# An attention and feed-forward block on one core: first transfer split, opening moments reordered, last root moved to GpSimd, new instruction orders

### What does this kernel compute?

```python
def attn(data, W1, b1, W2):
    sq = jnp.sum(data * data, axis=-1, keepdims=True)
    normed = data * jax.lax.rsqrt(jnp.maximum(sq, 1e-12))
    sim = jnp.einsum('bnd,bmd->bnm', normed, normed)
    counter = jnp.sum(jax.nn.relu(sim), axis=-1, keepdims=True)
    counter = jax.nn.softplus(counter @ W1 + b1)
    return jnp.concatenate([data, counter], axis=-1) @ W2

def ffn(x, ...):
    h = silu(tlin(x, w1_w, w1_s)) * tlin(x, w2_w, w2_s)
    h = gelu(tlin(h, h1_w, h1_s), approximate=False)
    h = gelu(tlin(h, h2_w, h2_s), approximate=False)
    return tlin(h, w3_w, w3_s)

x = x + layernorm(attn(layernorm(x)))
x = x + layernorm(ffn(layernorm(x)))
```

### What was edited?

Group 0 of x comes in two transfers of 128 KB, one on SyncE's queue and one on ScalarE's. The statistics of a group are split from the rest of `ln0`, and those of group 1 stand ahead of group 0's inverse root. ScalarE's rows of group 0 are split around group 1's root. The last group's first half takes its root as a power on GpSimd, and its result stands ahead of the second half's output step. The lists of ScalarE, PE, VectorE and GpSimd are reordered in many places; ScalarE loads one table more than before.

```diff
-            sync.dma_start(x[:, 0], x_dram[0]).then_inc(x_in[0], 16)
+            sync.dma_start(x[:, 0, 0:GT // 2], x_dram[0][:, 0:GT // 2]).then_inc(x_in[0], 16)
...
+            nc.scalar.dma_start(x[:, 0, GT // 2:GT], x_dram[0][:, GT // 2:GT]).then_inc(x0_rest_in, 16)
             nc.scalar.preload_act_table_set("sqrt_and_others")
             root(0)
-            n_rows(0)
+            n_rows(0, [0, 1])
             root(1)
+            n_rows(0, [2, 3])
             n_high(0)
...
             silu(1, [2])
             silu(1, [3])
-            nc.scalar.preload_act_table_set("natural_log_exp_and_others")
-            softplus_exp(3)
-            z_positive(3)
-            softplus_ln(3)
             nc.scalar.preload_act_table_set("gelu_and_others")
             gelu(0, 0, [0])
...
             gelu(0, 0, [3])
+            z_positive(3)
             gelu(0, 1, [0])
+            norm2(2)
             gelu(0, 1, [1])
             gelu(0, 1, [2])
+            nc.scalar.preload_act_table_set("natural_log_exp_and_others")
+            softplus_exp(3)
+            a_high(2)
+            softplus_ln(3)
+            nc.scalar.preload_act_table_set("gelu_and_others")
             gelu(0, 1, [3])
...
             nc.scalar.preload_act_table_set("sqrt_and_others")
-            last_root(0)
             last_root(1)
...
             keep_busy(WARM_UP)
+            keep_busy(1)
             n_transpose(0)
+            n_transpose(1)
             keep_busy(2)
-            n_transpose(1)
             sim_half(0, 0, 0)
-            keep_busy(1)
             sim_half(0, 0, 1)
...
+            def ln0_stats(g):
+                dve.wait_ge(x_in[g], 16)
+                for t in range(GT):
+                    if g == 0 and t == GT // 2:
+                        dve.wait_ge(x0_rest_in, 16)
+                    stats_step[g] = step(nc.vector.bn_stats(stats[:, 0, g % 2, t], x[:, g, t]))
...
+            ln0_stats(0)
             ln0(0)
+            ln0_stats(1)
             inverse_root(0)
             ln0(1)
             inverse_root(1)
             n_rows(1)
+            ln0_stats(2)
             n_low(0)
-            columns()
             n_low(1)
...
+            result(3, 0)
             ffn_out(3, 1)
             ffn_moments(3, 1)
-            result(3, 0)
             result(3, 1)
...
             rstd_pow(3, 2)
+            rstd_pow(3, 3, 0)
```

More of the change, by code:

```diff
@@ L100, in build @@
         pow0 = sb("pow0", [P, G, 2 * GT])
-        root3 = sb("root3", [P, GT])
+        root3 = sb("root3", [P, GT // 2])
         gq = sb("gq", [P, G, GT])
@@ L138, in build @@
         x_in = [sem(f"x_in{g}") for g in range(G)]
+        x0_rest_in = sem("x0_rest_in")
         ident_in, cols_in, aw_in, s3_in, up_in, h1_in, h2_in, w3_in = (
@@ L336, in row_length, with rstd_pow @@
                 nc.gpsimd.tensor_tensor(gq[:, g], gq[:, g], base0[:, g, 0:GT], ALU.mult).then_inc(gq_ready, 1)
-            def rstd_pow(n, g):
+            def rstd_pow(n, g, h=None):
                 pool.wait_ge(base_ready[n], g + 1)
-                nc.gpsimd.tensor_tensor(rstd[:, n - 1, g], base[:, n - 1, g], neg_half[:, 0:GT],
+                t = slice(tiles(h)[0], tiles(h)[-1] + 1)
+                nc.gpsimd.tensor_tensor(rstd[:, n - 1, g, t], base[:, n - 1, g, t], neg_half[:, t],
                                         ALU.pow).then_inc(rstd_ready[n], 1)
@@ L375, in _ @@
             row_length(1)
-            row_length(2)
-            row_length(3)
             rstd_pow(1, 0)
@@ L381, in _ @@
             rstd_pow(2, 1)
+            row_length(2)
             rstd_pow(1, 2)
+            rstd_pow(2, 2)
+            row_length(3)
+            shift(2)
             rstd_pow(1, 3)
-            rstd_pow(2, 2)
-            shift(2)
             rstd_pow(2, 3)
@@ L402, in last_root, with n_rows @@
                 t = slice(tiles(h)[0], tiles(h)[-1] + 1)
-                nc.scalar.activation(root3[:, t], base[:, 2, G - 1, t], ACT.Sqrt).then_inc(root3_ready, 1)
-            def n_rows(g):
+                nc.scalar.activation(root3[:], base[:, 2, G - 1, t], ACT.Sqrt).then_inc(root3_ready, 1)
+            def n_rows(g, ts):
                 act.wait_ge(shift0_ready, 1)
-                for t in range(GT):
+                for t in ts:
                     ins = nc.scalar.activation(nrm[:, g, t], x[:, g, t], ACT.Identity, bias=shift0[:, t:t + 1],
@@ L527, in _ @@
             relu_sums(0, [0])
-            weights_high(1)
+            attn_weights_high()
             root(2)
@@ L532, in _ @@
             relu_sums(0, [2])
-            weights_high(2)
+            weights_scaled(1)
             relu_sums(0, [3])
@@ L537, in _ @@
             z_size(0)
-            relu_sums(0, [5])
-            attn_weights_high()
-            n_high(3)
             nc.scalar.preload_act_table_set("natural_log_exp_and_others")
             softplus_exp(0)
+            relu_sums(0, [5])
+            n_high(3)
             relu_sums(0, [6])
+            softplus_ln(0)
+            z_positive(0)
             relu_sums(0, [7])
-            z_positive(0)
-            softplus_ln(0)
             relu_sums(1, [0])
             z_size(1)
-            relu_sums(1, [1])
             softplus_exp(1)
@@ L552, in _ @@
             softplus_ln(1)
+            relu_sums(1, [1])
             relu_sums(1, [2])
+            weights_high(1)
+            weights_high(2)
             relu_sums(1, [3])
-            weights_scaled(1)
             relu_sums(1, [4])
@@ L558, in _ @@
             softplus_exp(2)
+            z_positive(2)
             relu_sums(1, [5])
-            z_positive(2)
             relu_sums(1, [6])
+            a_high(0)
             softplus_ln(2)
-            a_high(0)
             relu_sums(1, [7])
@@ L567, in _ @@
             silu(0, [1])
-            weights_scaled(2)
             a_high(1)
+            z_size(3)
             silu(0, [2])
@@ L573, in _ @@
             up_hi(0, 1)
+            up_hi(0, 2)
             silu(1, [0])
-            up_hi(0, 2)
             silu(1, [1])
             up_hi(0, 3)
-            z_size(3)
+            up_hi(1, 0)
+            weights_scaled(2)
             silu(1, [2])
             silu(1, [3])
-            nc.scalar.preload_act_table_set("natural_log_exp_and_others")
-            softplus_exp(3)
-            z_positive(3)
-            softplus_ln(3)
             nc.scalar.preload_act_table_set("gelu_and_others")
             gelu(0, 0, [0])
+            up_hi(1, 1)
             gelu(0, 0, [1])
-            up_hi(1, 0)
-            up_hi(1, 1)
             up_hi(1, 2)
@@ L593, in _ @@
             gelu(0, 0, [3])
+            z_positive(3)
             gelu(0, 1, [0])
+            norm2(2)
             gelu(0, 1, [1])
             gelu(0, 1, [2])
+            nc.scalar.preload_act_table_set("natural_log_exp_and_others")
[3 more added lines that the diff above has]
+            nc.scalar.preload_act_table_set("gelu_and_others")
             gelu(0, 1, [3])
-            norm2(2)
             gelu(1, 0, [0])
+            silu(2, [0])
+            silu(2, [1])
             gelu(1, 0, [1])
-            a_high(2)
             gelu(1, 0, [2])
             gelu(1, 0, [3])
-            silu(2, [0])
             gelu(1, 1, [0])
-            silu(2, [1])
+            gelu(1, 1, [1])
             norm2(3)
-            gelu(1, 1, [1])
             silu(2, [2])
+            silu(2, [3])
             a_high(3)
-            silu(2, [3])
             up_hi(2, 0)
             up_hi(2, 1)
+            up_hi(2, 2)
             gelu(1, 1, [2])
-            up_hi(2, 2)
             gelu(1, 1, [3])
@@ L621, in _ @@
             silu(3, [2])
+            silu(3, [3])
             up_hi(3, 0)
             up_hi(3, 1)
-            silu(3, [3])
+            up_hi(3, 2)
             gelu(0, 2, [1])
-            up_hi(3, 2)
             gelu(0, 2, [2])
@@ L656, in n_transpose @@
                 if g == 0:
-                    pe.wait_ge(n_rows_act, 1)
+                    pe.wait_ge(n_rows_act, 2)
                 elif g < BG:
@@ L837, in ffn @@
             def ffn(general):
-                attn_data(2)
                 up(0, general, [0])
@@ L842, in ffn @@
                 a_transpose(1)
+                counter(3)
                 up(0, general, [2])
                 up(0, general, [3])
-                counter(3)
                 up(1, general, [0])
                 up(1, general, [1])
+                attn_counter(2)
                 up(1, general, [2])
@@ L850, in ffn @@
                 hidden(0, 0, general, [0])
-                attn_counter(2)
-                attn_data(3)
                 hidden(0, 0, general, [1])
-                attn_counter(3)
                 hidden(0, 0, general, [2])
@@ L859, in ffn @@
                 hidden(0, 1, general, [2])
+                a_transpose(2)
+                attn_data(3)
                 hidden(0, 1, general, [3])
                 hidden(1, 0, general, [0])
+                up(2, general, [0])
+                up(2, general, [1])
```

(121 more changed lines are left out.)

### Where does the old version spend its time?

One profiled execution on the slowest core, in us unless ns is written; L12 is line 12 of the kernel. 1 busy time (PEld: TensorE's weight loads), 2 busy tenths in 40 slices (PEclk: granted clock), 3 DMA queues, 4 the chain that ended last, 5 costly groups with the idle time before them and its releaser, 6 DMA issues.

```text
span 134.5 us, 2389 instructions
## 1 busy us (share of the span) xinstructions
PE 119.1 (89%) x741; PEld 63.1 (47%) x741; DVE 118.3 (88%) x383; ACT 107.8 (80%) x190; POOL 21.4 (16%) x40
## 2 busy tenths in 40 slices
PE   6999899997996789799999999999999999999700
PEld 2343364752653325454434448447444444778500
DVE  0889999989999999899999999899897999488780
ACT  3357999999999999998789779897688777747810
POOL 2000392004232000040270050000000250021000
PEclk9999999999999999999999999999999999999985
DMA  4899500000000000000000000000000002202001
GB/s 146 256 284 399 168 0 0 5 0 2 0 0 0 0 5 0 2 0 0 5 0 0 0 0 5 0 0 0 0 5 5 0 0 78 78 5 78 0 28 59
DMA packets 3757, 5.43 MB, mean 40 GB/s; under 512 B 416, under 2 KB 1824, under 8 KB 3744
## 3 DMA queue, kind: packets, MB, share of 16 engines
q1 hardware_dynamic: 3744, 5.25, 11.7%
HBM read 4.20 MB, written 1.05 MB: 39 GB/s over the span
## 4 chain that ended last, share of the span: by engine, by line
PE 47%; ACT 34%; DVE 9%; issue 7%; POOL 0%; DVEq 0%; ACTq 0%; POOLq 0%
PE ps_two L745 15%; PE ps_two L748 15%; ACT relu_sink L424 9%; PE ps_row L908 5%; ACT ho_hi L502 3%; ACT silu_f L490 3%; PE ps_up L745 3%; PE ps_up L748 3%; ACT gelu_f L517 2%; ACT z_abs L460 2%; DVE stats L966 2%; ACT z_pos L466 1%; ACT he_hi L513 1%; ACT z_abs L472 1%; PE ps_two L818 1%
## 5 line engine op out<-in xcount | busy, mean ns | idle before, releaser
L341 POOL TENSOR_TENSOR rstd<-base,neg_half 128x4 f32<-128x4 f32 x11 | 13.7, 1247 | 85.0 <-DVE base L976 85.0
L745 PE MATMUL ps_two<-he_hi,w_hi 128*128 128x512 f16 (+1 forms) x80 | 25.4, 336 | 0.6
L748 PE MATMUL ps_two<-he_lo,w_his 128*128 128x512 f16 (+1 forms) x80 | 25.4, 336 | 0.0
L748 PE MATMUL ps_two<-ho_lo,w_his 128*128 128x512 f16 x64 | 24.3, 379 | 0.0
L745 PE MATMUL ps_two<-ho_hi,w_hi 128*128 128x512 f16 x64 | 24.3, 379 | 0.0
L517 ACT ACTIVATE gelu_f<-ps_two,colk 128x512 f32<-128x512 f32 (+1 forms) x36 | 22.9, 636 | 0.0
L513 ACT ACTIVATE ho_hi<-ps_two,colk 128x512 f16<-128x512 f32 (+1 forms) x20 | 12.0, 600 | 6.3 <-PE ps_two L748 6.2
L424 ACT ACTIVATE relu_sink<-ps_up 128x1024 f32<-128x1024 f32 x16 | 16.4, 1032 | 0.7 <-PE ps_up L678 0.7
L513 ACT ACTIVATE he_hi<-ps_two,colk 128x512 f16<-128x512 f32 x16 | 11.0, 690 | 5.1 <-PE ps_two L748 5.0
L745 PE MATMUL ps_up<-a_hi,w_hi 128*128 128x512 f16 x32 | 12.1, 378 | 2.6 <-DVE gate_f L1095 1.3
L676 PE MATMUL ps_up<-n_hi 128*128 128x512 f16 x32 | 12.2, 382 | 2.0 <-ACT relu_sink L424 1.5
(11 more groups left out here) (132 smaller groups left out, 248.1 us busy)
## 6 DMA issues: line engine op xcount, KB each, us to landing
wf<-h_w SPq DMA_DIRECT2D x2, 1024.0 KB, 9.4
x<-data SPq DMA_DIRECT2D x4, 256.0 KB, 3.2
wf<-up_w SPq DMA_DIRECT2D x1, 512.0 KB, 5.7
out<-x SPq DMA_DIRECT2D x2, 256.0 KB, 2.0
out<-x SPq DMA_DIRECT2D x4, 128.0 KB, 1.7
wf<-w_w SPq DMA_DIRECT2D x1, 256.0 KB, 10.7
aw<-attn_w SPq DMA_DIRECT2D x1, 128.0 KB, 3.7
ident<-identity SPq DMA_DIRECT2D x1, 64.0 KB, 3.3
```

Source lines behind the costliest of these rows:

```text
L341: nc.gpsimd.tensor_tensor(rstd[:, n - 1, g], base[:, n - 1, g], neg_half[:, 0:GT], ALU.pow).then_inc(rstd_ready[n], 1)
L745: nc.tensor.matmul(dst, w_hi[:, w], hi, start=first, stop=False)
L748: return nc.tensor.matmul(dst, w_for_lo, lo, start=False, stop=last)
```

### How long did it take before?

| what | value |
|---|---|
| median of 3 runs | 136.36 us (136.33 to 136.47) |
| profiled execution, its own time | 136.29 us |
| its span | 134.5 us |
| PE busy | 119.1 us, 89% of the span |
| DVE (VectorE) busy | 118.3 us, 88% |
| ACT (ScalarE) busy | 107.8 us, 80% |
| POOL (GpSimd) busy | 21.4 us, 16% |
| chain that ended last | PE 47%, ACT 34%, DVE 9%, issue 7% |
| GpSimd power (L341), 11 times | 1247 ns mean |
| transfer of one group of x, 256 KB | 3.2 us median from issue to landing |

### What did the forecast say?

Bound by a VectorE and ScalarE chain in the first ten microseconds, ScalarE from 12 to about 60 us, then PE; 136.36 - 0.2 - 0.5 - 0.65 = 135.0 us, range 133.7 to 136.5.

### Faster or slower?

The edit saved 1.1% of the run time.

The changed kernel took 134.60 us in the median of four runs (134.40 to 134.66), against 136.42 us for the kernel before: a ratio of 0.9888, 95% interval 0.9845 to 0.9932. The profiled execution took 134.58 us, with a span of 132.8 us against 134.5.

A forecast was written before the change was run, and what follows sets the result against it.

The forecast's parts named there:

- the opening: First ten microseconds: group 1's statistics ahead of group 0's inverse root and a split first transfer, net gain 0.2 us.
- the middle: Stretch where ScalarE, then PE, is full: moving the last group's softplus wins back 0.5 us of PE's lost time.
- the end: Tail behind the last output product: loses the first half's pair and a reciprocal, some 0.65 us net.
- The end, VectorE's part: First half's pair, 0.61 us, moves into VectorE's 0.57 us wait ahead of the last output product, which absorbs nearly all.
- the new order takes the last group's softplus ... out of the full stretch: Softplus moves to where ScalarE has slack; gates and GELUs start some 2.5 us sooner, for one more 1.28 us table load.
- The named way to slower: Softplus block with its additional table load holds the GELUs until PE runs dry, losing about 2 us: 137.0 us; slower 0.18.
- The split transfer: At the kernel's start, half the first transfer should start the statistics about 0.3 us sooner.

### Why was the prediction right in its time and wrong in its terms?

Predicted were 135.0 us, in a range of 133.7 to 136.5; measured 134.60. The forecast summed three gains: 0.2 us in the opening, 0.5 us in the middle, 0.65 us at the end. Two of the three terms came out otherwise, in opposite directions. Up to the last output step 0.7 us of gain were forecast, and 0.63 us of loss came, a miss of 1.3 us; behind it 0.65 us were forecast and 2.33 came, a miss of 1.7 us the other way. That the time ended 0.4 us from the forecast is luck.

**The main cause.** The whole gain comes from the tail. With the tail part alone (power on GpSimd, first half's result moved forward) the kernel before took 133.92 us, 2.0% less; with everything but the tail it took 136.74 us, which is no gain (ratio 1.0015, 0.9997 to 1.0033). The tail works in two ways. In the changed kernel VectorE's work behind the last output step fell from 3.14 to 2.45 us, and the last store, which ends the kernel, landed in 1.7 us where it had taken 3.3; with the tail alone it was 2.46 us and again 1.7.

**The end, VectorE's part: right.** The prediction let the first half's pair vanish into VectorE's 0.57 us wait and took 0.65 us off the end. It measured 0.69 us off in the changed kernel and 0.70 us with the tail alone, where the output step started at 127.59 us against 127.61: the wait absorbed the pair whole. GpSimd's power took 0.80 us on two columns, not the 1.25 us of four, and was done in time (at 126.87 us, for a pair that starts at 127.59).

**The end, the store: not in the sum.** The prediction stopped at the last result and took the time from there to the end as fixed. It wasn't: it went from 3.75 to 2.11 us. In the kernel before, an instruction fetch that starts at 131.4 us takes 1.5 us of one DMA engine while the last store runs, and nine of that store's packets come only as the fetch ends. With the first half's result moved forward, its store meets an earlier fetch (128.8 us in the changed kernel) and lands in 3.2 us, unwaited for, and the last store runs clear of the next one. That fetch and late packets share an engine is inferred from their times, which agree in all six traces; no run moved a fetch alone. That the queue is not the cause was tested: with nothing changed in the kernel before but the last store moved to ScalarE's queue, this store took 3.3 us still, and the kernel 136.64 us. Nor is it that two stores run close together: two equal ones, 0.5 us apart at 123.2 and 123.7 us with no fetch near them, both landed in 1.7 us. The Trainium skill, page Runtime: NRT & Kernel Launch, section Instruction fetch mechanics, says that an engine's sequencer fetches its instructions in blocks of 16 KiB over a DMA queue of its own; the trace agrees, with 8 packets of 0.13 MB on the instruction queue q8, 16 KB each; a second instruction queue, q14, carries five of some 8 KB.

**The middle: wrong in sign.** The step that failed is "the new order takes the last group's softplus ... out of the full stretch", worth 0.5 us of PE's lost time. Its first half happened: ScalarE's table load ahead of the GELUs came 2.1 us sooner, where 2.5 were forecast, and PE had done 0.9 us more work at 60 us. But at 80 us it was 0.7 us behind. The term that should be a gain of 0.5 us measured a loss of 0.6 at the last output step, and that with the opening's gain in it. The change had put the row lengths of the last group, two small products, on GpSimd between the power and the shift of group 2, while ScalarE's list now wants that shift at 62.34 us. GpSimd delivered it at 63.84 us; ScalarE waited 1.54 us and PE then 1.09 and 0.79 us. With these row lengths moved ahead of group 2's powers, and nothing else, the changed kernel took 133.00 us, 1.6 us less, and its last output step came 0.92 us sooner than in the kernel before (126.69 against 127.61 us). So the opening and the new order together gave these 0.92 us, over the 0.7 us forecast, once GpSimd's list followed them.

**The named way to slower: half right.** The prediction feared that PE would run dry around the softplus block, because of its additional table load of 1.28 us. PE did run dry there, but mostly for the GpSimd step in front of the block. With that step moved and the table loads left as they are, PE's wait behind the block was 0.53 us, and the kernel was faster than the one before and the changed one.

**The opening: right size, one reason wrong.** 0.2 us were predicted, and the first ReLU starts 0.21 us sooner (11.59 against 11.80 us). With the second group's statistics put first, the first group's inverse root came 0.49 us later (0.6 forecast) and the second group's 0.29 us sooner (7.18 against 7.47 us; 0.4 forecast). The prediction left out that the column constants, which VectorE computed between the two low parts (9.56 to 10.2 us), were moved away too; how the 0.21 us divides was not separated. The split transfer, credited with 0.3 us, brought the first statistics no sooner (3.43 against 3.36 us), as half the bytes landed in 2.7 and 2.9 us and the whole had landed in 2.6. What 0.2 us at the first ReLU are worth at the end was not isolated.

### What carries over to other kernels?

The sum of a change must run to the end of the span: the landing of the last store is a term, and where it is longer than that of equal stores in the same trace (3.3 against 1.7 us here), look for what stands in its way, as the work ahead of it may shift the two apart. A step that moves earlier takes its whole chain of small helpers with it: before a consumer is advanced by microseconds, look at what else stands in the list of the engine that feeds it, even one that is 16% busy. And when a bundle of changes gains, undo its parts one by one: here the tail alone gained 2.5 us, and the rest, added to it, gave 0.7 back (133.92 to 134.60) until a single line moved.

### What did the runs show of the hardware?

An instruction fetch of 16 KB took 1.0 to 1.5 us of one DMA engine near the end of the six traces (its share of 16 engines times the window: 2.4% over 4.0 us before), and a store of 128 KB that met it landed in 2.7 to 3.3 us in place of 1.7, from SyncE's queue and from ScalarE's alike. The Trainium skill, page DMA: Bandwidth & Descriptors, section Issuing engines are not separate DMA queues, says that transfers run on the same 16 engines whatever engine starts them; the 3.3 us on either queue agree. What sets the moment of the fetch was not tried.

GpSimd's small steps became slow beside VectorE's weight split. The second row-length product (`gq`) took 0.20 us in the kernel before and 1.07 us in the changed kernel, from 61.03 us, with VectorE's two splits (both inputs in SBUF) running from 60.83 to 63.18 us; the negated mean behind it took 1.16 us and ended at 63.24, against 0.42 us in the kernel before. The Trainium skill, page SBUF — State Buffer, section SBUF: two separate sides, says that VectorE and GpSimd share a port pair under a lock held for the whole instruction, and that a VectorE operation with two SBUF inputs so holds off a GpSimd operation that reads SBUF. The trace agrees: each slow step ends within 0.1 us of the end of one of the two splits, if the 2.35 us are halved. With the row lengths moved ahead, the `gq` product took 0.20 us again, and the shift, now beside the split from 61.18 us, took 1.00 us in place of 0.46 and ended within 0.1 us of the first split's end. No run moved the split itself.
